# Layer 3 attention of a four-layer audio tower: first batch in halves, a written order for GpSimd, side work by a step table, exponential table loaded early

## The chip, the cores and the metric

The kernel runs on one core of a Trainium2 chip. A core has TensorE (PE, matmuls and transposes; its weight loads are listed as PEld), VectorE (DVE), ScalarE (ACT), GpSimd (POOL) and SyncE (SP, which only issues transfers here). Each takes its instructions strictly in order, and they wait for each other by semaphores. The metric is the device time of one execution in microseconds (us); lower is better.

## The reference, cut to what matters

```python
h = tok(x)                                     # (4, 746, 128)
h = h + L0_attn(layernorm(h)); h = h + L0_ffn(layernorm(h))
h = h + L1_attn(layernorm(h)); h = h + L1_ffn(layernorm(h))
h = h + L2_attn(layernorm(h)); h = h + L2_ffn(layernorm(h))     # 16 experts, 2 for each token
h = h + L3_attn(layernorm(h)); h = h + L3_ffn(layernorm(h))

def L3_attn(x, W_qk, W_v, b_v):
    scores = einsum('bid,de,bje->bij', x, W_qk, x) / sqrt(128)
    scores = scores + (j - i) * 0.5
    scores = where(j > i, -inf, scores)
    attn = softmax(scores)
    v = einsum('bjd,ed->bje', x, W_v) + b_v
    return einsum('bij,bje->bie', attn, v)
```

The layer norm has no weights: (x - mean) / sqrt(var + 1e-5) over the 128 features of each row.

## The kernel before, in words

The four batches have 746 rows each, held as NT = 6 tiles of 128 rows, 24 tiles in all (`h`, `xn`). The whole program is one stream of work per engine; the change lies in the stage between the last expert block of layer 2 and the start of layer 3's mixture, which is layer 3's attention.

**What comes in.** The expert blocks of layer 2 have written their results to memory (`ys`). For each tile and each of its two experts GpSimd issues one indirect transfer that fetches 128 rows of `ys` into `yg` (L1315, `gather_results`); 48 such requests for the four batches. A half is three tiles, so six requests, and has a semaphore of its own. VectorE then adds them into `h`, weighted by the gates (`combine`, L2296, six instructions per half).

**The norm of a batch** ("A3" ahead of attention, "F3" ahead of the mixture) runs over three engines: VectorE takes statistics of six tiles (`tile_stats` L1869, `variances` L1879 and L1881, together the "stats"), GpSimd raises the variance to the power -0.5 (`rsqrt`, L1323, here "the root"), VectorE writes the normalized rows `xn` (`norm_result`, L1887, "the rows"), TensorE transposes them (`norm_turn`, L486, "the turn") into the PSUM tiles `turn[0]` and `turn[1]`, one for each half, and ScalarE copies them to `xT`. `NORMS` (L41) is the one list that says in which order the norms go through the engines, and `norm_count` (L57) turns it into counts to wait for. GpSimd also adds the value bias to `h` once a batch's rows are written (`shift`, L1333).

**Attention.** `project3(b, 0)` makes the queries of batch b (two matmuls of 384 columns, to `turn[0]`, `turn[1]`), `project3(b, 1)` its values (called keys in the new code; six matmul groups, half 0 to `turn[0]`, half 1 to `turn[1]`). Then a pipeline of steps, s = 6b + t for tile t of batch b (L1046 on TensorE, L1705 on ScalarE, L2470 on VectorE). In step s TensorE computes the scores of tile s (`scores3`, to `wide[s % 2]`), the side work of the step, transposes the probabilities of step s-2 (`turn_rows`) and multiplies those of step s-3 with the values (`values3`, to `accs`). The mask is causal, so tile t needs t+1 key tiles: steps grow from t = 0 to t = 5. VectorE takes the negated maximum (L2475), ScalarE the exponential with its row sum (`exp`), VectorE the reciprocal (L2480), and at last VectorE adds the scaled result to `h` (L2489).

**What sets the order.** The engines have the same list of steps, and side work is hung into it by `STREAM["A3"]` (L95) and `side_jobs`: for batch q of "A3" stats in step 6(q-1)+2, rows in +3, the turn in +4. For "F3" stats, rows and turn come in steps 6(q+1)+4, +5, +7. The queries of the next batch are made in step 6(q-1)+5, its values in 6q. Its halves are added in steps 6(q-1) and +1 (L2481). Batch 0 is done whole ahead of step 0. GpSimd's order (`norms`, L1336): the requests of batch 0 (12) and of half 0 of batch 1 (6), root A3,0, half 1 of batch 1 (6), shift 0, half 0 of batch 2 (6), root A3,1, half 1 of batch 2, shift 1, half 0 of batch 3, root A3,2, half 1 of batch 3, shift 2, root F3,0, root A3,3, shift 3, root F3,1, `shared_inputs(0)` (three additions for the mixture, L1399 to L1401), root F3,2.

SyncE's queue holds the load of layer 3's expert weights, which waits until all of layer 2's results are added (L1202), then the rows `xn` of each "F3" batch to memory (L1174).

Of the kernel before, what the change touches and what calls it, by code (L numbers as in the profile page):

```python
# [60 lines left out]


# [32 lines left out]
STREAM = {"A1": ((9, 10, 11), (1, 2, 4)), "A2": ((3, 4, 6, 7, 8), (0, 1, 2)), "A3": ((4, 5, 7), (2, 3, 4))}  # L95
# [47 lines left out]
def build(nc, a, xs_dram, ys_dram, out):  # L143
    ctx = ExitStack()
    with ctx:
# [305 lines left out]
        def _(pe):  # L451
# [28 lines left out]
            def norm_turn(stage, b):  # L480

                for half in range(2):
                    pe.wait_ge(xn_ready, 2 * norm_count(stage, b) - 1 + half)
# [520 lines left out]
            def project3(b, what):  # L1004
                if what == 0:
                    turned("A3", b)
                for half in range(2):
                    opened(turn[half])
                    if what == 0:
                        ins = mm(turn[half].t[:, 0:HALF], W["wqk3"][:, :], xs(b, half * HALF, HALF))  # L1010
                    else:
                        for j in range(3):
                            ins = mm(turn[half].t[:, j * P:(j + 1) * P], xs(b, (3 * half + j) * P, P), W["wv3"][:, :])
                    filled(turn[half], ins, ("A3" + "uv"[what], b, half))

            def scores3(b, t):
                if t == 0:
                    for half in range(2):
                        moved("A3u", b, half)
# [10 lines left out]
            def values3(b, t):  # L1030
                if t == 0:
                    for half in range(2):
                        moved("A3v", b, half)
# [8 lines left out]
            norm_turn("A3", 0)  # L1042
            for what in range(2):
                project3(0, what)
            pe.wait_ge(consts_ready, 5)
            for s in range(NTT + 3):  # L1046
                if s < NTT:
                    scores3(*divmod(s, NT))
                if s % NT == NT - 1 and s < NTT - NT:
                    project3(s // NT + 1, 0)  # L1050
                if s % NT == 0 and 0 < s < NTT:
                    project3(s // NT, 1)
                side_turns("A3", s)
# [4 lines left out]
                if s >= 3:  # L1058
                    values3(*divmod(s - 3, NT))

# [79 lines left out]
        def _(sp):  # L1140
# [30 lines left out]
            def tokens_out(i, b):  # L1171

                sp.wait_ge(xn_ready, 2 * norm_count(f"F{i}", b))
# [55 lines left out]
        def _(pl):  # L1229
# [80 lines left out]
            def gather_results(m, b, halves=(0, 1)):  # L1310

                for i in halves:
                    for k in range(m.k):
                        for g in half_tiles(m, b, i):
                            pl.indirect_dma_start(yg[:, k + 2 - m.k, g, :], None, ys_dram[0:m.blocks * P, :],  # L1315
                                                  bass.IndirectOffsetOnAxis(ap=pos_i[:, k, g:g + 1].bitcast(U32), axis=0),
                                                  bounds_check=m.blocks * P - 1, oob_is_err=False)\
                              .then_inc(yg_in[m.name, b, i], 16)

            def rsqrt():  # L1320
                rn[0] += 1
                pl.wait_ge(var_ready, rn[0])
                pl.tensor_tensor(rstd[:, :], ve[:, :], nhalf[:, :], ALU.pow).then_inc(rstd_ready, 1)  # L1323

            def shift(layer, b):

                pl.wait_ge(xn_ready, 2 * norm_count(f"A{layer}", b))
                if layer == 1:
                    pl.wait_ge(*free_of["bpo1",])
                if layer == 2:  # L1330
# [3 lines left out]
                                 ALU.add).then_inc(shifted, 1)  # L1334

            def norms(layer):  # L1336
# [6 lines left out]
                if layer:  # L1343
                    results_out(m)
                    gather_results(m, 0)
                if layer == 3:
                    gather_results(m, 1, (0,))
# [11 lines left out]
                for what, b in NORMS:  # L1359
                    if what[1] == str(layer):  # L1360
                        if (what, b) == ("F3", B - 1):
                            continue
                        rsqrt()
                        if (what, b) == ("F3", 1):
                            shared_inputs(0)
                        if layer == 3 and what[0] == "A" and b + 1 < B:
                            gather_results(m, b + 1, (1,))
# [4 lines left out]
                        if layer == 3 and what[0] == "A" and b + 2 < B:  # L1372
                            gather_results(m, b + 2, (0,))
# [79 lines left out]
        def _(act):  # L1453
# [9 lines left out]
            def norm_turn(stage, b):  # L1463
                for half in range(2):
# [224 lines left out]
            def project3(b, what):  # L1689
                for half in range(2):  # L1690
                    if what == 0:
                        evac(turn[half], ("A3u", b, half), uT3[:, b % 2, half * HALF:(half + 1) * HALF], turn[half].t[:, 0:HALF],
                             scale=P ** -0.5)
                    else:
                        evac(turn[half], ("A3v", b, half), flat(v3[:, b % 2, 3 * half:3 * half + 3, :]), turn[half].t[:, 0:HALF])
# [6 lines left out]
            norm_turn("A3", 0)  # L1702
            for what in range(2):
                project3(0, what)
            for s in range(NTT + 3):  # L1705
                if s % NT == NT - 1 and s < NTT - NT:
                    project3(s // NT + 1, 0)
# [985 lines left out]
```

## Time and profile before

| | us |
|---|---|
| median of three runs | 1734.11 (1728.97 to 1737.76) |
| the profiled execution | 1731.37 |
| its span in the trace | 1729.6 |
| the stage: first request to the last of VectorE's additions | 1226.27 to 1344.87 |
| TensorE busy over the span | 1398.0 (81%) |
| VectorE | 1109.7 (64%) |
| ScalarE | 774.0 (45%) |
| GpSimd | 464.2 (27%) |

Times in the trace are counted from the start of the span. An engine's busy time is that of its instructions; a matmul's end is modelled, and one with 128x128 float32 shows twice in the count since it goes through in two passes. The granted clock (PEclk) is 1.00 at 2.4 GHz and 0.50 at 1.2 GHz.

### The profile page before, as it was taken

The numbers are of one execution on the slowest core, as the hardware profiler recorded it, in microseconds if no ns is written. First come the engines' busy times: TensorE is split into PE (matmuls) and PEld (weight loads), VectorE is DVE, ScalarE is ACT, GpSimd is POOL, SyncE is SP. The second block draws the span as 40 slices with busy tenths as digits, with TensorE's granted clock in tenths as the row PEclk, the third lists the DMA queues.
The fourth block names the chain that finished last, engine by engine and source line by source line (L and its number), as shares of the span: only waits on it lengthen the run. The fifth ranks groups of instructions, "written<-read, shape, count | busy, mean of one in ns | idle before, by whom it ended". The sixth has DMA issues, their size and how long they took to land.

```text
span 1729.6 us, 40608 instructions
## 1 busy us (share of the span) xinstructions
PE 1398.0 (81%) x15056; PEld 1009.6 (58%) x15056; DVE 1109.7 (64%) x2932; ACT 774.0 (45%) x1991; POOL 464.2 (27%) x458
## 2 busy tenths in 40 slices
PE   3899999989974958894947883699389778899896
PEld 2455555555553946673935562699267435688754
DVE  3698988989865426665437876555367143478757
ACT  1555555555521525561315551365145222478711
POOL 4000000000002542200751100355573024434274
PEclk8899999999995979896978996699699889999998
DMA  5324232323304210222215001123114000012221
GB/s 89 88 52 94 69 81 57 94 58 83 73 23 132 69 34 11 56 106 74 63 32 183 10 19 47 38 70 70 45 42 144 19 1 1 20 49 60 48 56 52
DMA packets 99474, 104.27 MB, mean 60 GB/s; under 512 B 18390, under 2 KB 77063, under 8 KB 98773
## 3 DMA queue, kind: packets, MB, share of 16 engines
q1 hardware_dynamic: 89365, 81.36, 17.9%
q0 software_dynamic: 9920, 20.34, 5.1%
q8 instruction: 126, 2.06, 0.5%
q14 instruction: 63, 0.52, 0.1%
HBM read 52.26 MB, written 18.31 MB: 41 GB/s over the span
## 4 chain that ended last, share of the span: by engine, by line
PE 60%; DVE 19%; issue 8%; ACT 6%; POOL 4%; DMA 2%; SPq 1%; ACTq 0%; POOLq 0%; DVEq 0%
PE wide L478 28%; PE accs L478 14%; PE turn L478 12%; POOL shared L1315 3%; ACT shared L1459 3%; DVE shared L2011 2%; DVE attn_w L2036 2%; ACT shared L1798 2%; DVE shared L2239 1%; PE turn L486 1%; DVE xn L1887 1%; PE turn L536 1%; DVE st L1869 1%; DVE nm L2430 1%; PE turn L746 1%
## 5 line engine op out<-in xcount | busy, mean ns | idle before, releaser
L478 PE MATMUL wide<-shared 128*128 128x128 f32 (+2 forms) x3104 | 431.6, 360 | 33.7 <-ACT shared L1459 20.2
L478 PEld LDWEIGHTS wide<-shared 128*128 128x128 f32 (+2 forms) x3104 | 273.0, 180 | 131.3 <-issue 72.6
L478 PE MATMUL accs<-shared 128*128 (+6 forms) x2762 | 274.0, 265 | 59.2 <-DVE shared L2188 47.2
L478 PEld LDWEIGHTS accs<-shared 128*128 128x128 f32 (+2 forms) x2762 | 250.3, 171 | 71.0 <-issue 43.4
L1298 POOL DMA_INDIRECT shared<-xs,idx x172 | 177.0, 1029 | 284.3 <-PE turn L746 150.8
L1459 ACT ACTIVATE shared<-wide,attn_w 128x746 f32<-128x746 f32 x192 | 169.4, 882 | 187.0 <-DVE attn_w L2036 186.8
L1323 POOL TENSOR_TENSOR rstd<-ve,nhalf 128x6 f32<-128x6 f32 x35 | 46.9, 1341 | 727.8 <-DVE ve L1881 715.6
L2036 DVE TENSOR_REDUCE attn_w<-wide 128x1 f32<-128x746 f32 x192 | 177.3, 924 | 59.7 <-PE wide L478 58.3
L1459 ACT ACTIVATE shared<-wide,shared 128x128 f32<-128x128 f32 x564 | 158.0, 376 | 104.2 <-PE wide L478 70.7
L2011 DVE STREAM_TRANSPOSE shared<-shared 128x768 f32<-128x768 f32 x192 | 185.5, 966 | 0.0
L1315 POOL DMA_INDIRECT shared<-ys,pos_i x138 | 142.3, 1031 | 92.6 <-issue 39.2
L1459 ACT ACTIVATE shared<-turn 128x384 f32<-128x384 f32 (+4 forms) x218 | 95.9, 460 | 49.7 <-PE turn L478 26.3
L486 PE MATMUL turn<-ident,xn 128*128 128x128 f32 x180 | 34.2, 326 | 99.4 <-issue 51.9
L486 PEld LDWEIGHTS turn<-ident,xn 128*128 128x128 f32 x180 | 23.3, 163 | 112.7 <-issue 70.7
L2224 DVE COPY shared<-shared 128x512 f32 x116 | 50.4, 435 | 59.0 <-issue 49.0
L1459 ACT ACTIVATE xT<-turn 128x384 f32<-128x384 f32 (+1 forms) x60 | 27.4, 482 | 124.6 <-PE turn L486 124.1
L478 PE MATMUL turn<-shared,w_sh 32*64 32x192 f32 x1536 | 74.6, 331 | 6.7 <-DVE h L1971 5.3
L2239 DVE TENSOR_SCALAR shared<-wide,shared 128x128 f32<-128x128 f32 x224 | 63.1, 344 | 25.8 <-ACT shared L1798 24.1
L1459 ACT ACTIVATE shared<-wide,nm 128x746 f32<-128x746 f32 (+3 forms) x72 | 57.0, 796 | 43.0 <-DVE nm L2430 33.0
L478 PEld LDWEIGHTS turn<-shared,w_sh 32*64 32x64 f32 x1536 | 57.0, 133 | 30.2 <-issue 25.6
L478 PE MATMUL accs<-shared,w_sh 32*64 32x192 f32 x1536 | 74.4, 332 | 0.0
L478 PE MATMUL accs<-shared,attn_w 32*64 32x192 f32 x1536 | 73.8, 328 | 0.4 <-issue 0.4
(318 smaller groups left out, 2406.2 us busy)
## 6 DMA issues: line engine op xcount, KB each, us to landing
attn_w<-attn_w SPq DMA_DIRECT2D x128, 96.0 KB, 2.1
w_sh<-attn_w SPq DMA_DIRECT2D x128, 96.0 KB, 2.1
ys<-shared SPq DMA_DIRECT2D x172, 64.0 KB, 1.5
shared<-in_L2w SPq DMA_DIRECT2D x32, 256.0 KB, 5.3
shared<-shared SPq DMA_DIRECT2D x30, 192.0 KB, 3.0
xs<-xn SPq DMA_DIRECT2D x14, 384.0 KB, 2.8
shared<-in_L3w SPq DMA_DIRECT2D x20, 256.0 KB, 5.7
shared<-in_L0w SPq DMA_DIRECT2D x16, 256.0 KB, 5.6
```

The lines of the kernel that those rows point to most:

```text
L478: return pe.matmul(o, l, r, start=start, stop=stop)
L486: ins = pe.transpose(turn[half].t[:, j * P:(j + 1) * P], xn[:, b * NT + 3 * half + j, :], ident[:, :])
L536: ins = pe.transpose(turn[half].t[:, (j - 3 * half) * P:(j - 3 * half + 1) * P], src[:, j * P:(j + 1) * P], ident[:, :])
L1298: pl.indirect_dma_start(xg[:, j % XG, :], None, xs_dram, bass.IndirectOffsetOnAxis(ap=idx[:, j:j + 1].bitcast(U32), axis=0), bounds_check= ...
L1315: pl.indirect_dma_start(yg[:, k + 2 - m.k, g, :], None, ys_dram[0:m.blocks * P, :], bass.IndirectOffsetOnAxis(ap=pos_i[:, k, g:g + 1].bitc ...
L1323: pl.tensor_tensor(rstd[:, :], ve[:, :], nhalf[:, :], ALU.pow).then_inc(rstd_ready, 1)
L1459: ins = act.activation(dst, src, func, **kw)
L1798: ins = act.activation(e3[:, j % 2, c, :], wide[j % 2].t[:, 0, c * P:(c + 1) * P], ACT.Exp, bias=bias[:, c, j:j + 1])
L2011: dve.transpose(pT0[:, n % 2, r % 2, r // 2, :], p0[:, g % 2, :]).then_inc(turned0, 1)
L2036: dve.tensor_reduce(nm0[:, n % 2, r:r + 1], wide[g % 2].t[:, :, 0:SC], AX.XY, ALU.max, negate=True).then_inc(max_ready, 1)
L2224: dve.tensor_copy(w1c[:, s % 2, :], w[:, bass.ds(e, 1), 0:4 * P].rearrange("p a c -> p (a c)"))\
L2239: ins = dve.tensor_scalar(r3[:, c, :], wide[j % 2].t[:, 0, c * P:(c + 1) * P], biasm[:, c, j:j + 1], -1.0, ALU.add, ALU.max)
```

## The change

A table `side3(s)` says for layer 3 which side work each step has, in place of `STREAM["A3"]` and of the conditions in the three loops, and `NORMS3` and `rows_done` count the norms of layer 3 in their new order. Batch 0 is done by halves: half 0 ahead of step 0 and the rest within steps 0 to 3. Batch 1 has its stats, rows and turn in step 5 and its queries and values in step 6. For batches 2 and 3 half 0 is added in step 6(q-1)+1, half 1 and the stats in +3, rows and turn in +4, queries in +5, values in 6q. The values' half 0 goes to `turn[1]` and half 1 to `turn[0]`. GpSimd's requests, roots and shifts stand in one written order (`norms3`), with `shared_inputs(0)` after the root of F3,2. ScalarE runs one exponential on a single column of `ident` at the start of the stage, into a sum that is overwritten later.

```diff
+NORMS3 = [("A3", 0), ("A3", 1)]
+for _q in range(2, B):
+    NORMS3 += [("A3", _q), ("F3", _q - 2)]
+NORMS3 += [("F3", B - 2), ("F3", B - 1)]
+def rows_done(stage, b, half):
+    if stage[1] == "3":
+        return 2 * (norm_count("A3", 0) - 1) + 2 * NORMS3.index((stage, b)) + 1 + half
+    return 2 * norm_count(stage, b) - 1 + half
+def side3(s):
+    jobs = [("u", "A3", 0, (0,), 0), ("v", "A3", 0, (0,), 1),
+            ("add", "A3", 0, (1,), 1), ("stats", "A3", 0, (1,), 1), ("rows", "A3", 0, (1,), 2), ("late turn", "A3", 0, (1,), 2),
+            ("u", "A3", 0, (1,), 3), ("v", "A3", 0, (1,), 3),
+            ("add", "A3", 1, (0,), 3), ("add", "A3", 1, (1,), 5), ("stats", "A3", 1, (0, 1), 5), ("rows", "A3", 1, (0, 1), 5),
+            ("late turn", "A3", 1, (0, 1), 5), ("u", "A3", 1, (0, 1), 6), ("v", "A3", 1, (0, 1), 6)]
+    for q in range(2, B):
+        m = NT * (q - 1)
+        jobs += [("add", "A3", q, (0,), m + 1), ("add", "A3", q, (1,), m + 3), ("stats", "A3", q, (0, 1), m + 3),
+                 ("rows", "A3", q, (0, 1), m + 4), ("turn", "A3", q, (0, 1), m + 4),
+                 ("u", "A3", q, (0, 1), m + 5), ("v", "A3", q, (0, 1), m + 6)]
+    for q in range(B - 1):
+        m = NT * (q + 1)
+        jobs += [("stats", "F3", q, (0, 1), m + 4), ("rows", "F3", q, (0, 1), m + 5), ("turn", "F3", q, (0, 1), m + 7)]
+    return [job for *job, at in jobs if at == s]
...
-STREAM = {"A1": ((9, 10, 11), (1, 2, 4)), "A2": ((3, 4, 6, 7, 8), (0, 1, 2)), "A3": ((4, 5, 7), (2, 3, 4))}
+STREAM = {"A1": ((9, 10, 11), (1, 2, 4)), "A2": ((3, 4, 6, 7, 8), (0, 1, 2))}
...
TensorE
+            def keys3(b, halves):
+                for half in halves:
+                    opened(turn[1 - half])
+                    for j in range(3):
+                        ins = mm(turn[1 - half].t[:, j * P:(j + 1) * P], xs(b, (3 * half + j) * P, P), W["wv3"][:, :])
+                    filled(turn[1 - half], ins, ("A3v", b, half))
...
-            norm_turn("A3", 0)
-            for what in range(2):
-                project3(0, what)
+            norm_turn("A3", 0, (0,))
             pe.wait_ge(consts_ready, 5)
             for s in range(NTT + 3):
+                for what, stage, q, halves in side3(s):
+                    if what == "u" and s % NT in (0, 3):
+                        queries3(q, halves)
                 if s < NTT:
                     scores3(*divmod(s, NT))
-                if s % NT == NT - 1 and s < NTT - NT:
-                    project3(s // NT + 1, 0)
-                if s % NT == 0 and 0 < s < NTT:
-                    project3(s // NT, 1)
-                side_turns("A3", s)
+                for what, stage, q, halves in side3(s):
+                    if what == "u" and s % NT not in (0, 3):
+                        queries3(q, halves)
+                    if what == "v":
+                        keys3(q, halves)
+                    if what == "turn":
+                        norm_turn(stage, q, halves)
                 if 2 <= s < NTT + 2:
                     b, t = divmod(s - 2, NT)
                     moved("S3", b, t)
                     turn_rows(p3[:, t % 3, :], ("T3", b, t), t + 1)
                 if s >= 3:
                     values3(*divmod(s - 3, NT))
+                for what, stage, q, halves in side3(s):
+                    if what == "late turn":
+                        norm_turn(stage, q, halves)
...
GpSimd
+            def norms3(m):
+                def gather(q, *places):
+                    if q < B:
+                        for t in places:
+                            gather_tiles(m, q, t // 3, (q * NT + t,))
+                gather(0, 0, 1, 2, 3)
+                rsqrt(slice(0, 3))
+                gather(0, 4, 5)
+                gather(1, 0, 1)
+                rsqrt(slice(3, NT))
+                gather(1, 2)
+                shift(3, 0)
+                gather(1, 3, 4, 5)
+                gather(2, 0, 1)
+                rsqrt()
+                gather(2, 2)
+                shift(3, 1)
+                gather(2, 3, 4, 5)
+                for q in range(2, B):
+                    gather(q + 1, 0, 1)
+                    rsqrt()
+                    gather(q + 1, 2)
+                    rsqrt()
+                    shift(3, q)
+                    gather(q + 1, 3, 4, 5)
+                rsqrt()
+                shared_inputs(0)
...
ScalarE
-            norm_turn("A3", 0)
-            for what in range(2):
-                project3(0, what)
+            act.activation(ssum[:, 0, 0:1], ident[:, 0:1], ACT.Exp)
+            norm_turn("A3", 0, (0,))
...
VectorE
-            combine_before("A3", 0)
-            norm(0)
+            def side3_norms(s):
+                for what, stage, q, halves in side3(s):
+                    if what == "add":
+                        combine(MIXES[2], q, h, gw, halves)
+                    if what == "stats":
+                        if stage == "F3":
+                            for name, t in last_adds["3"]:
+                                moved(name, q, t)
+                        half_stats(q, halves)
+                    if what == "rows":
+                        norm_result(q, range(3 * halves[0], 3 * halves[-1] + 3))
+            combine(MIXES[2], 0, h, gw, (0,))
+            half_stats(0, (0,))
+            norm_result(0, range(3))
...
-                if s < NTT - NT and s % NT < 2:
-                    combine(MIXES[2], s // NT + 1, h, gw, (s % NT,))
-                side_norms("A3", s)
+                side3_norms(s)
```

On VectorE the side work of a step comes after the maximum of the step's scores and the reciprocal, and ahead of the addition of step s-3, before as after.

## Rows read from the trace of the kernel before

**Rows 1.** The chain that ended last, in order of time: two of GpSimd's pieces.

```profile
1250.96 1.12 POOL shared L1315
...
1258.61 1.82 POOL h L1333
```

**Rows 2.** Busy time by stretch: the steps of batch 1 (PE, PEld, DVE, ACT, POOL, PEclk, DMA).

```profile
1279.00:1298.20 19.20, 18.51 (x123) 14.26 (x123) 14.60 (x62) 10.23 (x28) 13.89 (x14) 1.00 0.15 39
```

**Rows 3.** GpSimd's timeline: start, duration, instruction, idle time before and its releaser.

```profile
1226.27 0.99 POOL L1315 DMA_INDIRECT shared<-ys,pos_i  x1 [15.29 <-DVE nm L2464]
...
1249.40 1.36 POOL L1323 TENSOR_TENSOR rstd<-ve,nhalf 128x6 f32<-128x6 f32 x1
...
1289.05 1.35 POOL L1323 TENSOR_TENSOR rstd<-ve,nhalf 128x6 f32<-128x6 f32 x1 [1.90 <-DVE ve L1881]
...
1300.01 1.35 POOL L1323 TENSOR_TENSOR rstd<-ve,nhalf 128x6 f32<-128x6 f32 x1
```

**Rows 4.** VectorE's timeline ahead of step 0.

```profile
1235.28 1.72 DVE L2296 SCALAR_TENSOR_TENSOR h<-shared,gw,h 128x128 f32<-128x128 f32 x6 [9.78 <-DMA shared<-ys,pos_i]
...
1250.80 1.62 DVE L1887 TENSOR_SCALAR xn<-h,mv,rstd 128x128 f32<-128x128 f32 x6 [3.88 <-POOL rstd L1323]
```

**Rows 5.** TensorE's timeline, steps 0 to 6.

```profile
1251.76 1.62 PE L486 MATMUL turn<-ident,xn 128*128 128x128 f32 x6 [29.32 <-issue]
...
1258.70 0.27 PE L478 MATMUL wide<-wmask,ident 128*128 128x128 bf16 x2
...
1270.57 0.55 PE L486 MATMUL turn<-ident,xn 128*128 128x128 f32 x3 [3.24 <-DVE xn L1887]
...
1279.05 0.28 PE L478 MATMUL wide<-wmask,ident 128*128 128x128 bf16 x2
```

**Rows 6.** ScalarE's timeline, step 0.

```profile
1259.41 1.28 ACT L1459 ACT_TABLE_LOAD   x1
```

**Rows 7.** VectorE's timeline, steps 8 to 11.

```profile
1286.95 1.26 DVE L1869 BATCH_NORM_STATS2 st<-h 128x6 f32<-128x128 f32 x6
...
1288.79 0.17 DVE L1881 TENSOR_SCALAR ve<-mv 128x6 f32<-128x6 f32 x1
...
1289.13 0.68 DVE L2475 TENSOR_REDUCE nm<-wide 128x1 f32<-128x512 f32 x1
...
1290.50 1.63 DVE L1887 TENSOR_SCALAR xn<-h,mv,rstd 128x128 f32<-128x128 f32 x6 [0.62 <-POOL rstd L1323]
...
1301.47 1.63 DVE L1887 TENSOR_SCALAR xn<-h,mv,rstd 128x128 f32<-128x128 f32 x6 [4.86 <-POOL rstd L1323]
```

**Rows 8.** TensorE's timeline, steps 10 to 13.

```profile
1291.41 0.55 PE L486 MATMUL turn<-ident,xn 128*128 128x128 f32 x3 [0.35 <-DVE xn L1887]
...
1298.64 1.50 PE L478 MATMUL turn<-w_wv,xT 128*128 128x128 f32 x12
1300.15 1.02 PE L536 MATMUL turn<-ident,shared 128*128 128x128 f32 x5
...
1304.46 0.52 PE L486 MATMUL turn<-ident,xn 128*128 128x128 f32 x3 [1.43 <-ACT shared L1459]
```

**Rows 9.** Busy time and granted clock by stretch after TensorE's idle 3.24 us.

```profile
1272.00:1273.00 1.00, 1.00 (x6) 1.00 (x6) 0.34 (x2) 0.70 (x2) 0.70 (x2) 0.50 0.17 45
...
1275.00:1276.00 1.00, 1.00 (x5) 0.60 (x4) 0.00 (x0) 0.00 (x0) 0.93 (x1) 0.92 0.24 66
```

**Rows 10.** Timelines of GpSimd, VectorE and TensorE, steps 17 and 23 to 25.

```profile
1318.51 1.45 POOL L1399 TENSOR_TENSOR attn_w<-xT 128x754 f32<-128x754 f32 x1
...
1318.65 4.96 DVE L1887 TENSOR_SCALAR xn<-h,mv,rstd 128x128 f32<-128x128 f32 x6
...
1338.01 1.62 DVE L1887 TENSOR_SCALAR xn<-h,mv,rstd 128x128 f32<-128x128 f32 x6 [0.33 <-POOL rstd L1323]
...
1340.02 0.82 PE L486 MATMUL turn<-ident,xn 128*128 128x128 f32 x6
```

**Rows 11.** Instructions of one line: ScalarE's first use of layer 3's expert weights.

```profile
L1787 ACT ACTIVATE shared<-shared x56: 629/630/682, 1490.6 to 1630.6; 128x512 f32 x56
```

More of the change, by code:

```diff
@@ L478, in mm, with norm_turn @@
                 return pe.matmul(o, l, r, start=start, stop=stop)
-            def norm_turn(stage, b):
-                for half in range(2):
-                    pe.wait_ge(xn_ready, 2 * norm_count(stage, b) - 1 + half)
+            def norm_turn(stage, b, halves=(0, 1)):
+                for half in halves:
+                    pe.wait_ge(xn_ready, rows_done(stage, b, half))
                     opened(turn[half])
@@ L1030, in values3 @@
             def values3(b, t):
-                if t == 0:
-                    for half in range(2):
-                        moved("A3v", b, half)
+                if t % 3 == 0:
+                    moved("A3v", b, t // 3)
                 moved("T3", b, t, 0)
@@ L1344, in norms @@
                     results_out(m)
+                if layer == 3:
+                    norms3(m)
+                    return
+                if layer:
                     gather_results(m, 0)
-                if layer == 3:
-                    gather_results(m, 1, (0,))
                 if layer == 1:
@@ L1371, in norms @@
                             shift(layer, b)
-                        if layer == 3 and what[0] == "A" and b + 2 < B:
-                            gather_results(m, b + 2, (0,))
             def distances():
@@ L1461, in evac, with norm_turn @@
                     ins.then_inc(ring.free, 1)
-            def norm_turn(stage, b):
-                for half in range(2):
+            def norm_turn(stage, b, halves=(0, 1)):
+                for half in halves:
                     n = HALF if half == 0 else T - HALF
@@ L1688, in _, with queries3, keys3 @@
             act.wait_ge(stage_done, 7)
[L1689 to L1695, printed above, removed]
+            def queries3(b, halves):
+                for half in halves:
+                    evac(turn[half], ("A3u", b, half), uT3[:, b % 2, half * HALF:(half + 1) * HALF], turn[half].t[:, 0:HALF],
+                         scale=P ** -0.5)
+            def keys3(b, halves):
+                for half in halves:
+                    evac(turn[1 - half], ("A3v", b, half), flat(v3[:, b % 2, 3 * half:3 * half + 3, :]),
+                         turn[1 - half].t[:, 0:HALF])
             def probs_turned3(b, t, half):
@@ L1720, in _ @@
                     probs_turned3(*divmod(s - 2, NT), 1)
+                for what, stage, q, halves in side3(s):
+                    if what == "late turn":
+                        norm_turn(stage, q, halves)
             act.wait_ge(loaded["mix3"], n_loads["mix3"])
@@ L1874, in norm_stats, with variances, norm_result @@
                 variances()
-            def variances():
+            def variances(tiles=range(NT)):
                 settle()
-                for t in range(NT):
+                for t in tiles:
                     ins = dve.bn_aggr(mv[:, t, :], st[:, t, :])
                 then(ins)
-                dve.tensor_scalar(ve[:, :], mv[:, :, 1], EPS, None, ALU.add).then_inc(var_ready, 1)
-            def norm_result(b, tiles=range(NT)):
-                if 0 in tiles:
+                part = slice(tiles[0], tiles[-1] + 1)
+                dve.tensor_scalar(ve[:, part], mv[:, part, 1], EPS, None, ALU.add).then_inc(var_ready, 1)
+            def norm_result(b, tiles=range(NT), first=True):
+                if first:
                     rsqrt_var()
@@ L2464, in _, with half_stats @@
             dve.memset(nm[:, :, :], 0.0).then_inc(stage_done, 1)
-            combine_before("A3", 0)
-            norm(0)
+            def half_stats(b, halves):
+                tiles = range(3 * halves[0], 3 * halves[-1] + 3)
+                tile_stats(b, tiles, h)
+                variances(tiles)
+            def side3_norms(s):
+                for what, stage, q, halves in side3(s):
+                    if what == "add":
[10 more added lines that the diff above has]
+            norm_result(0, range(3))
             for s in range(NTT + 3):
```

61 lines of the change are left out of this document (26 added, 35 removed).

## The prediction

> **What bounds the stage now.** I read the chain that ended last, in order of time, then the timelines of the four engines between 1226 and 1345 us, then busy time and granted clock by short stretches. The chain runs through GpSimd from the first request on [rows 1]: the stage begins with requests at 1226.27 and the first root starts only at 1249.40, behind 18 of them, so a request costs 23.13 / 18 = 1.30 us with the gap after it [rows 3]. VectorE had been adding since 1235.28 and then sat idle 3.88 us for that root; its rows start at 1250.80 [rows 4], TensorE's transposes at 1251.76 and the first scores at 1258.70 [rows 5]. That is 32 us in which TensorE does next to nothing. From step 6 on (1279.05) TensorE sets the pace: 18.51 us busy in 19.20 [rows 2]. So time is to be had at the head of the stage, and whatever makes TensorE wait after 1279 is paid in full. Outside this stage no instruction changes.
>
> **Head: first scores earlier.** The first six requests are the same as before, so half 0 of batch 0 is added at 1235.28 and done 1.72 later [rows 4]. Six tiles of stats take 2.01 us (1286.95 to 1288.96 [rows 7]), three about 1.2; the root takes 1.36 and some 0.1 to be seen: the rows start near 1239.7. From rows to scores it was 7.90 us (1250.80 to 1258.70), with both halves, two queries and all values in it; with half 0's turn and query alone I take 4.8, which lies between half of it and all of it. First scores near 1244.5, 14.2 earlier. ScalarE's table load of 1.28 us [rows 6], now run while ScalarE idles, is part of this lead and no gain of its own.
>
> **Head: what is left at step 6.** Step 3 needs half 1: its six requests end two later than the first root, the rest are in place at about 1246.2, VectorE adds them behind the maximum of step 1, and with stats (1.2) the second root starts near 1250.4. Rows 1251.8, turn 1252.8, query, copy: step 3's scores near 1256.5. Batch 1's requests: the last is the 24th. 23 pitches are 29.9 us; the two roots add 2.5 beyond the gaps in which they stand, the shift (1.82 [rows 1]) 1.7, GpSimd's waits for the two halves' stats 2.4: it goes out at 1262.8. The sixth request went out at 1226.27 + 6.5 = 1232.8 and was used at 1235.28, 2.5 later, so batch 1 is complete at 1265.3. TensorE ends step 5's scores at about 1266.0 by then. In step 5 stands the whole chain, queued on VectorE behind the maximum: maximum and reciprocal 1.1, adding half 1 1.7, stats 2.0, root 1.5, and 0.9 from rows to turn (1250.80 to 1251.76, 1290.50 to 1291.41 [rows 7, 8]): turn near 1273.3, with TensorE idle some 6 us ahead of it. Turn, copy and two queries at half clock, which I put at 4.4, bring the scores of step 6 to 1277.7. Before, they stood at 1279.05. Of 14.2 us **1.3 are left**. Bounds: 3.6 if VectorE is free as soon as the data is there, and -2 (a loss) if step 3 to 5 come 3 later.
>
> **Steps 10 and 16: the norm of the next batch one step later.** Before, the stats of batch 2 were in step 8 and the rows ready as TensorE came to the turn of step 10, which waited 0.35 us at 1291.41 [rows 8]. Now half 1 is added in step 9, behind the maximum that started at 1289.13 [rows 7]. From there: maximum and reciprocal 0.8 (0.68 of it in the row), adding 1.7 [rows 4], stats 2.0, 1.54 from their end to the rows (1288.96 to 1290.50), 0.9 to the turn: 6.9 us, so the turn is at 1296.1 in place of 1291.41, **4.7 later**. TensorE was done with step 10's scores at 1291.06, the turn's start less its wait; all that follows the turn stands behind it in order: paid in full. Step 16 is the same again: +9.4 for both. The lower end is 0, if work that I took as done was still queued on TensorE; the upper 12, if GpSimd's requests hold the root too (the root of batch 2 has ten requests, a shift and a root more behind the previous one; I find GpSimd free at 1290.4 and stats ready at 1293).
>
> **Clock.** An idle stretch of 3.24 us ahead of 1270.57 [rows 5] was followed by a granted clock of 0.50, 1.2 GHz, at 1272 and 0.92 at 1275 [rows 9]: about 3.2 us at half speed, 1.6 lost. Two new idle stretches of about 5 us: +3.2, between 0 and twice that. The one before step 6 had such a drop before too.
>
> **Values in swapped PSUM tiles.** Before, the transposes at 1300.15 followed the value matmuls at 1298.64 (1.50) without a gap [rows 8], since `turn[0]` had been emptied during half 1. Now half 1 is in `turn[0]` itself, the transposes' first tile, and must be copied first: 0.49 and the semaphores, 0.6. Three batches: +1.8, between 0 and 2.4.
>
> **Root of F3,0.** It stood behind six requests and a shift, so VectorE idled 4.86 us until 1301.47 [rows 7] with the next maximum behind, and TensorE idled 1.43 at 1304.46 [rows 8]. Now two requests stand before it: -1.6 with small waits beside it; at most -4.9.
>
> **`shared_inputs(0)`.** Before, it ran beside the rows of F3,1, and these took 4.96 us in place of 1.63 [rows 10]; TensorE had other work then. Now it follows the root of F3,2, exactly beside the rows of step 23, when little is left to cover it. The rows started at 1338.01, and the second half's transpose came 0.7 after they were done [rows 10]: 3.3 - 0.7 = +2.6, on the path to the end. The Trainium skill, SBUF — State Buffer, in its sections on the shared port pair, says that VectorE and GpSimd hold a common port pair exclusively for a whole instruction and that issue order decides which of them blocks. The trace's 4.96 agrees with GpSimd being first. By that rule, with VectorE first, GpSimd would wait instead and this term be nearly 0, the sum 2.6 less.
>
> **Nothing for the rest.** The load of layer 3's experts waits for the last adding, now in step 15, some 10 us later in time, but is first used at 1490.6 [rows 11]. The rows to memory stand behind it on SyncE and are needed later still.
>
> **Sum.** -1.3 + 9.4 + 3.2 + 1.8 - 1.6 + 2.6 = +14.1 us on the profiled execution's 1731.37: 1745.5. Its median of runs stands 2.7 higher, at 1734.11, and the runs spread by 9; I forecast 1747. A measurement of this kernel tells about 0.5%, 8.7 us, from no change.
>
> **Rivals.**
> - **The lead is kept (faster).** Place: the turns of steps 5 and 10. If TensorE, not VectorE, is behind there, so that rows stand ready, step 6 comes 3.6 earlier, steps 10 and 16 cost nothing, and VectorE's whole 4.86 is won: -8.5, less the swapped tiles, about 1725, or lower by the rest of the 14.2. It decides if VectorE's chain of 6.9 fits beside TensorE's work up to the turn, which in the trace was done 1.9 us after that chain's start (1289.13 to 1291.06). Against it is in-order VectorE, whose chain can't begin before step 9's scores exist. 0.13.
> - **Partly covered, no change.** Clock stays up, VectorE holds the port pair first, head at -3.6: -3.6 + 9.4 + 1.8 - 1.6 = +6.0, 1737 to 1740. 0.17.
> - **Requests hold it up further.** The stage is bound by GpSimd, with its waits for stats now inside the order: batch 2 and 3's roots late too, +12 and two more drops: about +20, 1754. 0.12.
> - **The table load does not stay away:** a copy in between loads another table and the first exponential loads again. Before, copies and exponentials alternated with one load, so I don't expect it; it would cost 1.28 under cover. In the cases above.
>
> **Chances.** The forecast with its like, 0.58, and the third rival give slower by over 0.5% 0.70; within 0.17; faster 0.13. The range leaves out the faster case and the far end of the third rival: 1729 to 1756.
>
> **What would show it.** Right: first scores at 1244 to 1245; step 6's scores within 2 us of 1279; TensorE idle about 5 us ahead of the turns of steps 10 and 16, released by the rows, with the granted clock at 0.5 after it; a gap of 0.6 before the transposes of steps 6, 12, 18; rows of about 5 us in step 23; no table load between the first query copy and the first exponential. Wrong: step 6 before 1275, or turns in steps 10 and 16 that wait under 1 us.

## The result and the profile after

Over seven runs of each kernel the median went from 1732.89 us (1728.97 to 1737.76) to 1746.45 us (1742.33 to 1751.56): a ratio of 1.0082 with a 95% interval of 1.0066 to 1.0098, **slower by 13.6 us or 0.8%**. The profiled execution after took 1748.83 us (span 1747.1), 17.5 more than that of before.

Only part of the 17.5 is the change. The first request of the stage starts at 1228.82 in place of 1226.27 [rows 3], behind the same code; in the profiles of this study it stands anywhere between 1226.09 and 1231.45. So all comparisons below are made on the **stage**: from the first request to the end of the last of VectorE's additions. It was 118.60 us and is 133.44, **+14.84**. The stage repeats closely: in the ten profiles with the new head (this one and nine of the experiments) the first scores come 17.72 to 17.81 us after the first request, and where nothing on the path differs (here, without the early exponential, with `shared_inputs(0)` earlier) the turns and scores from step 10 to 18 agree within 0.05. So where an experiment has a single run, its stage is what is read. GpSimd's timeline after, with two of its roots (times in us, duration, instruction, idle time before and its releaser):

```profile
1228.82 1.00 POOL L1356 DMA_INDIRECT shared<-ys,pos_i  x1 [15.29 <-DVE nm L2536]
...
1240.98 0.89 POOL L1364 TENSOR_TENSOR rstd<-ve,nhalf 128x3 f32<-128x3 f32 x1 [2.06 <-DVE ve L1953]
...
1289.84 1.00 POOL L1356 DMA_INDIRECT shared<-ys,pos_i  x1 [0.30 <-issue]
1293.70 1.35 POOL L1364 TENSOR_TENSOR rstd<-ve,nhalf 128x6 f32<-128x6 f32 x1 [2.87 <-DVE ve L1953]
```

The first root now waits for VectorE, not for 18 requests as in [rows 3]. The one of batch 2, at 1293.70, also waits for VectorE, 2.87 us: the requests ahead of it ended at 1290.84. TensorE's timeline after, answering to [rows 5, 8]:

```profile
1246.61 0.39 PE L510 MATMUL wide<-wmask,ident 128*128 128x128 bf16 x2 [0.58 <-ACT shared L1524]
...
1274.40 1.67 PE L518 MATMUL turn<-ident,xn 128*128 128x128 f32 x6 [6.09 <-DVE xn L1959]
1275.97 2.46 PE L510 MATMUL turn<-xT,w_wqk 128*128 128x384 f32 x4
1278.27 0.28 PE L510 MATMUL wide<-wmask,ident 128*128 128x128 bf16 x2
1278.38 0.44 PE L510 MATMUL wide<-xT,shared 128*128 128x128 f32 x2
1279.02 1.60 PE L510 MATMUL turn<-w_wv,xT 128*128 128x128 f32 x12 [0.19 <-ACT shared L1524]
1281.29 0.74 PE L568 MATMUL turn<-ident,shared 128*128 128x128 f32 x5 [0.67 <-ACT shared L1524]
...
1296.08 1.67 PE L518 MATMUL turn<-ident,xn 128*128 128x128 f32 x6 [4.95 <-DVE xn L1959]
...
1305.27 0.28 PE L510 MATMUL wide<-wmask,ident 128*128 128x128 bf16 x2
...
1324.28 1.67 PE L518 MATMUL turn<-ident,xn 128*128 128x128 f32 x6 [4.95 <-DVE xn L1959]
...
1333.03 0.27 PE L510 MATMUL wide<-wmask,ident 128*128 128x128 bf16 x2
```

The first scores (1246.61) stand 17.79 after the first request, where they stood 32.43 after it. The three later `128x128 bf16` rows are the scores of steps 6, 12 and 18, and each is preceded by a turn that waited for VectorE's rows: 6.09, 4.95, 4.95 us. The busy time by stretch, step 6 to step 12 (columns as in [rows 2], which is the same stretch of before):

```profile
1278.27:1305.27 27.00, 21.13 (x122) 16.02 (x121) 16.09 (x67) 10.07 (x26) 18.98 (x18) 0.87 0.13 33
```

27.00 us where it was 19.20, with the mean clock at 0.87. Laid out by marks, in us from the first request of each profile:

| mark | before | after | what the step added |
|---|---|---|---|
| scores of step 0 | 32.43 | 17.79 | -14.64 |
| scores of step 6 | 52.78 | 49.45 | lead now 3.33 |
| turn of step 10 | 65.14 | 67.26 | +5.45: stall 4.95 - 0.35, tiles 0.85 |
| scores of step 12 | 71.98 | 76.45 | +2.35: half clock |
| turn of step 16 | 87.04 | 95.46 | +3.95: stall 4.95 - 0.32, tiles 0.87, root F3,0 -1.55 |
| scores of step 18 | 93.88 | 104.21 | +1.91: half clock |
| last addition | 118.60 | 133.44 | +4.51: tiles 0.66, rows of step 23 3.85 |

The stalls are read from the rows (the turns of steps 10 and 16 waited 0.35 and 0.32 us before). The tiles are the new gaps of 0.67 and some 0.2 us around the value matmuls, in the last row the 0.66 that an experiment below gives. The -1.55 and the 3.85 are what is left over in their rows of the table.

**The stall.** VectorE's timeline after shows why the turn of step 10 waits:

```profile
1289.11 0.69 DVE L2565 TENSOR_REDUCE nm<-wide 128x1 f32<-128x512 f32 x1 [0.89 <-PE wide L510]
...
1289.91 1.67 DVE L2368 SCALAR_TENSOR_TENSOR h<-shared,gw,h 128x128 f32<-128x128 f32 x6
1291.61 1.26 DVE L1940 BATCH_NORM_STATS2 st<-h 128x6 f32<-128x128 f32 x6
...
1295.16 1.63 DVE L1959 TENSOR_SCALAR xn<-h,mv,rstd 128x128 f32<-128x128 f32 x6 [0.49 <-POOL rstd L1364]
```

The maximum of step 9, the adding of half 1, the stats, the root and the rows follow each other, with VectorE idle for only 0.49 us, for the root: 6.97 us from 1289.11 to TensorE's turn at 1296.08. TensorE had work for 2.0 of them.

**The clock.** Busy time and granted clock (the column before the last two) in stretches of 1 us after that stall:

```profile
1296.00:1297.00 1.00, 0.92 (x4) 0.66 (x5) 1.00 (x6) 0.00 (x0) 0.69 (x2) 0.50 0.03 8
...
1300.00:1301.00 1.00, 1.00 (x3) 0.29 (x2) 0.00 (x0) 0.00 (x0) 1.00 (x2) 0.50 0.00 0
1301.00:1302.00 1.00, 1.00 (x4) 0.67 (x3) 0.00 (x0) 0.00 (x0) 0.93 (x1) 0.62 0.00 0
1302.00:1303.00 1.00, 1.00 (x4) 0.57 (x3) 0.40 (x1) 0.00 (x0) 0.90 (x1) 1.00 0.00 0
```

0.50 (1.2 GHz) from 1296, full clock at 1302. So the stall is charged a second time.

**The tail.** GpSimd and VectorE in step 23, and TensorE's turn of step 25, three timelines of the kernel after:

```profile
1351.45 1.44 POOL L1464 TENSOR_TENSOR attn_w<-xT 128x754 f32<-128x754 f32 x1
...
1351.58 4.96 DVE L1959 TENSOR_SCALAR xn<-h,mv,rstd 128x128 f32<-128x128 f32 x6 [0.33 <-POOL rstd L1364]
...
1355.83 0.55 PE L518 MATMUL turn<-ident,xn 128*128 128x128 f32 x3 [2.06 <-DVE xn L1959]
```

The rows took 4.96 us in place of 1.62 [rows 10]; `shared_inputs(0)` had started 0.13 before them. Three of the six rows took 1.39 to 1.48 us, each about as long as one of GpSimd's three additions (1.44), and the other three 0.34.

### The profile page after: what moved, and what is told of

Same layout as the page of the kernel before. It is cut to its first block, busy times and chain, and to the rows that moved or that the text cites. A ratio compares the mean times of both kernels' runs of the same rounds, so it can differ in the third digit from the quotient of the medians.

```text
span 1747.1 us, 40606 instructions
## 1 busy us (share of the span) xinstructions
PE 1414.2 (81%) x15044; PEld 1021.6 (58%) x15056; DVE 1111.6 (64%) x2933; ACT 774.7 (44%) x1992; POOL 464.9 (27%) x459
## 3 DMA queue, kind: packets, MB, share of 16 engines
q8 instruction: 126, 2.06, 0.5%
## 4 chain that ended last, share of the span: by engine, by line
PE 61%; DVE 18%; issue 9%; ACT 5%; POOL 4%; DMA 1%; SPq 1%; ACTq 0%; DVEq 0%; POOLq 0%
PE wide L510 29%; PE accs L510 15%; PE turn L510 12%; POOL shared L1356 3%; ACT shared L1524 3%; DVE shared L2083 2%; DVE attn_w L2108 2%; ACT shared L1869 2%; PE turn L518 1%; DVE shared L2311 1%; DVE xn L1959 1%; PE turn L568 1%; DVE st L1940 1%; DVE nm L2502 1%; DVE shared L2255 1%
## 5 line engine op out<-in xcount | busy, mean ns | idle before, releaser
L510 PE MATMUL wide<-shared 128*128 128x128 f32 (+2 forms) x3104 | 436.2, 363 | 32.4 <-ACT shared L1524 18.7
L1364 POOL TENSOR_TENSOR rstd<-ve,nhalf 128x6 f32<-128x6 f32 (+1 forms) x36 | 47.3, 1315 | 751.8 <-DVE ve L1953 738.6
L510 PE MATMUL turn<-shared,attn_w 32*64 32x192 f32 x1536 | 73.4, 327 | 0.5
```

The source lines that it names most:

```text
L510: return pe.matmul(o, l, r, start=start, stop=stop)
L1364: pl.tensor_tensor(rstd[:, part], ve[:, part], nhalf[:, part], ALU.pow).then_inc(rstd_ready, 1)
```

## Experiments

Each is the kernel after with one edit, unless it says otherwise. "Stage" is that of its profiled execution, as above.

**One step earlier.** Adding of half 1 and stats of batches 2 and 3 in step 6(q-1)+2, rows in +3.

```diff
-        jobs += [("add", "A3", q, (0,), m + 1), ("add", "A3", q, (1,), m + 3), ("stats", "A3", q, (0, 1), m + 3),
-                 ("rows", "A3", q, (0, 1), m + 4), ("turn", "A3", q, (0, 1), m + 4),
+        jobs += [("add", "A3", q, (0,), m + 1), ("add", "A3", q, (1,), m + 2), ("stats", "A3", q, (0, 1), m + 2),
+                 ("rows", "A3", q, (0, 1), m + 3), ("turn", "A3", q, (0, 1), m + 4),
```

> The changed kernel with half 1 and the stats of batches 2 and 3 in step 6(q-1)+2 and the rows in +3, the turn still in +4. Theory (VectorE's chain of maximum, adding, stats, root and rows is too late for the turn): TensorE's idle 4.95 us ahead of the turns of steps 10 and 16 falls under 1 us, the granted clock stays up there, and the stage (first request to last addition, 133.4 us in the changed kernel) gets 11 to 14 shorter, 120 to 122. Rival (the requests hold the roots up): the idle time stays above 3 us, since the requests are in the same order, and the stage stays above 127.

Measured: 1738.91 us median of ten runs, ratio to the kernel before 1.0036 (1.0023 to 1.0048); stage 126.98, so -6.46. The direction held, the size did not: the turns still waited 2.38 and 2.06 us, and a clock at half speed still followed (8.52 and 8.35 us from turn to scores, 6.84 before). VectorE, ahead of the turn of step 10:

```profile
1284.81 1.66 DVE L2368 SCALAR_TENSOR_TENSOR h<-shared,gw,h 128x128 f32<-128x128 f32 x6 [0.37 <-DMA shared<-ys,pos_i]
1286.51 1.26 DVE L1940 BATCH_NORM_STATS2 st<-h 128x6 f32<-128x128 f32 x6
```

Half 1 is still added in the step of the stats, where before it had been added a step ahead of them, and the adding itself waited 0.37 for its data. So moving both by a step takes away about half of the stall. Moving the adding further up is not what removes the rest: the second try below does it, and its turns still wait 2.55 and 1.78 us, since the data then comes too late.

**Values back in their tiles.** Half 0 to `turn[0]`, half 1 to `turn[1]`, on TensorE and ScalarE.

```diff
-                    opened(turn[1 - half])
+                    opened(turn[half])
...
-                    filled(turn[1 - half], ins, ("A3v", b, half))
+                    filled(turn[half], ins, ("A3v", b, half))
```

> The changed kernel with the values' half 0 in turn[0] and half 1 in turn[1] as before. Theory: the gap of 0.67 us ahead of the transposes of steps 6, 12 and 18 and the one of 0.2 ahead of the value matmuls go, the stage gets 2.0 to 2.7 shorter than 133.4. Rival (the gap is cover for other work and comes back elsewhere): under 1.0.

Measured: one run of 1741.62, stage 129.49 (-3.95), more than expected. The gap of 0.67 and the 0.19 ahead of it are gone in steps 6, 12 and 18, and so is one in step 3, which I had not priced: 0.87, 0.80, 0.84 and 0.66, 3.17 in all, read from the marks. The other 0.78 is the clock's: from turn to scores it took 8.10 and 8.66 in steps 10 and 16 (9.19 and 8.75 after), but 0.40 more ahead of step 6.

**`shared_inputs(0)` earlier.** Behind the requests of batch 3, ahead of the root A3,3, where VectorE is not at the rows of step 23.

```diff
                     gather(q + 1, 3, 4, 5)
+                    if q == 2:
+                        shared_inputs(0)
                 rsqrt()
-                shared_inputs(0)
```

> The changed kernel with shared_inputs(0) ahead of the root of A3,3, while GpSimd is idle. Theory (port pair held by GpSimd beside the rows of step 23): rows of step 23 take 1.6 in place of 4.96, TensorE's idle 2.06 ahead of the turn of step 25 and the half clock after it go, the stage gets 3 to 4.5 shorter. Rival: VectorE's adding beside the three additions is slowed instead and delays the chain of step 15, gain under 1.5.

Measured: 1743.98, stage 129.60 (-3.84), as expected. VectorE's rows of step 23:

```profile
1351.30 1.63 DVE L1960 TENSOR_SCALAR xn<-h,mv,rstd 128x128 f32<-128x128 f32 x6 [0.33 <-POOL rstd L1364]
```

1.63 in place of 4.96, no idle time at the turn of step 25, and no drop of the clock behind it. Behind the scores of step 18 the stage is 3.80 shorter, so the tail's 3.85 is this block. The block itself has only moved: beside the three additions in their new place VectorE's adding of six took 4.04 us in place of 1.67, and the turn of step 16 came no later for it (95.42 for 95.46). VectorE, and GpSimd at the same time:

```profile
1310.87 4.04 DVE L2369 SCALAR_TENSOR_TENSOR h<-shared,gw,h 128x128 f32<-128x128 f32 x6
...
1311.67 1.64 POOL L1465 TENSOR_TENSOR attn_w<-xT 128x754 f32<-128x754 f32 x1 [2.24 <-ACT xT L1525]
```

**TensorE kept busy in the stall.** Seven matmuls of 384 columns into `turn[0]` ahead of the turns of steps 10 and 16. They are extra work; what they write is overwritten.

```diff
                     if what == "turn":
+                        if stage == "A3":
+                            opened(turn[0])
+                            for _ in range(7):
+                                mm(turn[0].t[:, 0:HALF], W["wqk3"][:, :], xs(q - 1, 0, HALF))
```

> The changed kernel with seven idle matmuls of 384 columns ahead of the turns of steps 10 and 16, into turn[0], overwritten by the transposes: TensorE is busy while it waits. Theory (the idle stretch also costs clock): granted clock 1.0 throughout steps 10 to 12 and 16 to 18, the turn at the same time or up to 0.5 later, turn to step 12's scores 6.9 to 7.4 us in place of 9.2, the stage 3 to 4.5 shorter. Rival (the clock costs nothing on the path): the stage within 1 us of 133.4.

Measured: 1742.29, stage 129.44 (-4.00), as expected. TensorE's timeline:

```profile
1288.81 4.68 PE L510 MATMUL turn<-xT,w_wqk 128*128 128x384 f32 x14
1293.91 0.55 PE L518 MATMUL turn<-ident,xn 128*128 128x128 f32 x3 [0.42 <-DVE xn L1963]
```

The turn comes at 67.29 from the first request, 67.26 without the extra work: it hides in the stall. From turn to scores it then takes 6.84 both times, as before the change, with the granted clock at 1.00 throughout. Busy time and granted clock from the first turn to the scores of step 12:

```profile
1293.91:1300.75 6.84, 6.55 (x36) 4.35 (x36) 5.46 (x24) 3.99 (x9) 5.23 (x5) 1.00 0.07 20
```

That is the clock's part alone: 2.35 + 1.91 = 4.26, and useless work buys it back (the stage keeps 4.00 of it; the last stretch came out 0.23 longer).

**The late norm alone, in the kernel before.** Nothing of the change but the steps: for batches 2 and 3 half 0 is added in 6(q-1)+1, half 1 and stats in +3, rows and turn in +4.

```diff
+        if stage == "A3" and what == "A3" and q >= 2:
+            jobs += [(phase, what, q) for phase, x in ((0, 3), (1, 4), (2, 4)) if at == x]
+            continue
...
-                if s < NTT - NT and s % NT < 2:
-                    combine(MIXES[2], s // NT + 1, h, gw, (s % NT,))
+                late3 = {0: (1, 0), 1: (1, 1), 7: (2, 0), 9: (2, 1), 13: (3, 0), 15: (3, 1)}
+                if s in late3:
+                    combine(MIXES[2], late3[s][0], h, gw, (late3[s][1],))
```

> The kernel before with one thing of the change alone: batches 2 and 3 have half 0 added in step 6(q-1)+1, half 1 in +3, stats in +3, rows and turn in +4; requests, head, PSUM tiles and shared_inputs as before. Theory: TensorE waits 4.9 us at the turns of steps 10 and 16 and runs on at half clock, stage 118.6 plus 10 to 14. Rival (it takes the new order of requests for the loss): the wait at the turns under 3 us, plus under 6.

Measured: 1744.24, stage 129.12, +10.52 on the kernel before. TensorE's turn of step 10 (the second waited 4.91):

```profile
1297.61 1.68 PE L489 MATMUL turn<-ident,xn 128*128 128x128 f32 x6 [4.94 <-DVE xn L1890]
```

The stalls are 9.2 more, turn to scores takes 7.90 and 8.23 (+2.4), and 1.06 of the old idle 1.43 [rows 8] goes: 10.5. The stall needs neither the new head nor GpSimd's new order.

**Without the early exponential.**

```diff
-            act.activation(ssum[:, 0, 0:1], ident[:, 0:1], ACT.Exp)
```

> The changed kernel without the early exponential. Theory: the table load comes back ahead of the first exponential and delays it by 1.1 to 1.3 us, and the stage stays within 0.5 of 133.4, since step 3 waits for the second half's rows anyway. Rival (the early load is worth its 1.28 us at the end): the stage 1.0 or more longer.

Measured: 1747.40, stage 133.38 (-0.06). The load is back, ScalarE's timeline:

```profile
1246.23 1.28 ACT L1524 ACT_TABLE_LOAD   x1 [1.06 <-PE wide L510]
1247.53 0.37 ACT L1524 ACTIVATE shared<-wide,nm 128x128 f32<-128x128 f32 x1
```

It runs in part beside the matmuls and the maximum, and the first exponential starts 20.10 us after the first request in place of 19.07: 1.03 late, near the 1.1 to 1.3 expected. Of this 0.19 is left at the second half's turn, and nothing at the scores of step 6 (49.45 both times).

**The three edits together**: one step earlier, tiles back, and `shared_inputs(0)` ahead of the root of F3,2.

```diff
-                rsqrt()
                 shared_inputs(0)
+                rsqrt()
```

> The changed kernel with three edits together: half 1 and stats of batches 2 and 3 one step earlier and their rows too, the values' halves in turn[0] and turn[1] as before, shared_inputs(0) ahead of the root of F3,2. Theory (the loss is the sum of these three, which alone gave 6.5, 3.9 and 3.8 us): stage 118 to 121, ratio to the kernel before 0.999 to 1.002. Rival (they cover one another): stage above 123.

Measured: 1732.26 median of ten, ratio 0.9997 (0.9984 to 1.0009); stage 119.67, as expected. The single gains, 6.46 + 3.95 + 3.84 = 14.25, nearly add up to the 13.77 here: **these three edits take back 13.8 of the 14.84**. They don't undo the late norm whole: the head is 3.8 ahead at step 6 (48.97 against 52.78), and turns that wait 2.90 and 2.63 eat that lead, so the kernel is no faster than before. The adding of half 1 of batch 2 here waited 0.88 us for its data.

**Using the lead, first try.** Tiles back and `shared_inputs(0)` as in the last one; for batches 2 and 3 both halves added in step 6(q-1)+1, stats in +2, rows in +3; the last requests of a batch ahead of the shift.

```diff
-        jobs += [("add", "A3", q, (0,), m + 1), ("add", "A3", q, (1,), m + 3), ("stats", "A3", q, (0, 1), m + 3),
+        jobs += [("add", "A3", q, (0,), m + 1), ("add", "A3", q, (1,), m + 1), ("stats", "A3", q, (0, 1), m + 2),
```

> The head of the change with the side work of batches 2 and 3 nearly as before: half 0 and half 1 added in step 6(q-1)+1, stats in +2, rows in +3, turn in +4; the requests of a batch's last three tiles ahead of the shift; values' tiles as before; shared_inputs(0) ahead of the root of F3,2. Theory (the head is worth 3.3 us at step 6 and everything else was loss): TensorE waits under 1 us at the turns of steps 10 and 16, stage 113.5 to 116.5, ratio 0.997 to 0.9995. Rival (two batches' rows can't be had in time with requests that start with halves): waits above 2 us, stage 118 or more.

Measured: 1735.68 median of twelve, ratio 1.0015 (1.0002 to 1.0028); stage 121.57. Missed. VectorE, and GpSimd at the same time:

```profile
1282.21 5.26 DVE L2367 SCALAR_TENSOR_TENSOR h<-shared,gw,h 128x128 f32<-128x128 f32 x12
...
1282.42 1.81 POOL L1374 TENSOR_TENSOR h<-h,w_bv 128x768 f32<-128x768 f32 x1
```

Twelve additions in one piece took 5.26 us where six take 1.67: the first of them took 2.18 us, until 0.16 after the end of GpSimd's shift, and the others about 0.35. TensorE's work with the values and its scores waited behind them (0.64 and 0.62), and its turns 2.02 and 1.79.

**Second try.** The same with half 0 added in 6(q-1), half 1 in +1, as in the kernel before.

```diff
+        jobs += [("add", "A3", q, (0,), m), ("add", "A3", q, (1,), m + 1), ("stats", "A3", q, (0, 1), m + 2),
```

> The previous version of the head (rows of batches 2 and 3 in +3, last requests ahead of the shift, values' tiles as before, shared_inputs ahead of the root of F3,2) with half 0 added in step 6(q-1), in which VectorE idles, and half 1 in +1. Theory (there the adding of twelve in one step, 5.26 us beside the shift, made the turns late by 2.0 and 1.8 us): x12 falls apart, turns of steps 10 and 16 wait under 1 us, stage 115.5 to 118, ratio 0.997 to 1.000. Rival (the arrival of the requests holds the turns): waits 1.5 us or more, stage 119 or more.

Measured: 1732.24 median of twelve, ratio 1.0001 (0.9990 to 1.0013); stage 118.65. Missed: the rival came nearer. VectorE's addings of half 1 of batches 2 and 3, and GpSimd's last request ahead of the first of them:

```profile
1281.43 1.00 POOL L1356 DMA_INDIRECT shared<-ys,pos_i  x1 [0.30 <-issue]
...
1284.13 1.69 DVE L2367 SCALAR_TENSOR_TENSOR h<-shared,gw,h 128x128 f32<-128x128 f32 x6 [2.04 <-DMA shared<-ys,pos_i]
...
1306.51 1.69 DVE L2367 SCALAR_TENSOR_TENSOR h<-shared,gw,h 128x128 f32<-128x128 f32 x6 [2.90 <-DMA shared<-ys,pos_i]
```

Now the data is late, and VectorE, with the next maximum behind it, waits for GpSimd's requests, which went out one behind the other with the usual 0.30 us between them from 1272.04 on. TensorE's turns waited 2.55 and 1.78.

**Third try.** Beside that, half 1 and stats of batch 1 in step 4, and its last requests ahead of shift 0.

```diff
-            ("add", "A3", 1, (0,), 3), ("add", "A3", 1, (1,), 5), ("stats", "A3", 1, (0, 1), 5), ("rows", "A3", 1, (0, 1), 5),
+            ("add", "A3", 1, (0,), 3), ("add", "A3", 1, (1,), 4), ("stats", "A3", 1, (0, 1), 4), ("rows", "A3", 1, (0, 1), 5),
```

> best_c with batch 1's half 1 and stats in step 4 and its last requests ahead of the shift. Theory (with the turn of step 5 bound by VectorE behind step 5's maximum and by requests): that turn 0.5 to 1.5 us earlier than in best_c and the stage 0.5 to 1.5 shorter. Rival (the shift now holds up step 3's addition, and VectorE in order behind it): no gain, within 0.5.

Measured: 1731.21 median of ten, ratio 0.9989 (0.9975 to 1.0004), stage 118.42: 0.23 less than the second try, not clearly faster than the kernel before. The turn of step 5 came 0.30 earlier (44.41 for 44.71). Missed too, and by what its rival said: the addition of step 3 now waits for the shift, with the next maximum behind it.

```profile
1268.39 0.35 DVE L2575 SCALAR_TENSOR_TENSOR h<-accs,rs,h 128x128 f32<-128x128 f32 x1 [2.37 <-POOL h L1374]
```

## Why the prediction came out as it did

The direction and the total held: +14.1 worked out, +14.84 in the stage and +13.6 between the medians, 1746.45 for 1747. Not all of its steps did; four were mis-sized, and that the total came out near is in part luck: I had the lead at step 6 too small by 2.0 us, and the losses of the clock (by 1.1), the tiles (0.6) and `shared_inputs(0)` (1.25) too small as well. The 1747 itself was not worked out: from 1734.11 the sum gives 1748.2, and the median of the kernel before came out at 1732.89.

- **First scores: held.** -14.2 predicted, -14.6 measured. The root of three tiles took 0.89 us, not the 1.36 of six. The table load is no part of this lead: without the early exponential the first scores come at 17.80.
- **What is left at step 6: right mechanism, too small.** -1.3 predicted, -3.3 measured, near the 3.6 of my upper bound. From the first request, TensorE ended step 5's scores at 38.4, where I had 39.7; the chain from there was as worked out (7.16 from the maximum to the turn); turn to scores took 3.87 and not 4.4. The lead shrinks from 14.6 to 3.3 in six steps. In this trace the adding of half 1 of batch 1 (1268.31) did not wait for its data but stood behind the maximum of step 5, which had waited 1.43 us for TensorE's scores. The third try moved it a step up, and its requests too, and won 0.30. How much the requests alone would allow is not shown.
- **Steps 10 and 16: held.** +9.4 predicted, 4.60 + 4.63 = +9.2 measured, released by VectorE's rows both times; the chain was 6.97 for my 6.9. The late norm alone in the kernel before repeats it (4.94 and 4.91). The lower bound of 0 and the rival of a lead that is kept fall with it: TensorE did not have the work.
- **Clock: too small.** +3.2 predicted from [rows 9], 2.35 + 1.91 = +4.26 measured, and shown by the extra matmuls that take it away. The half clock lasted longer than the one that I had read it from (over 5 us after the turn of step 10).
- **Swapped tiles: too small.** 0.6 each predicted, 0.85, 0.87 and 0.66 measured, +2.4 for +1.8, plus a fourth in step 3 that hides in the head. I had counted the second copy only; the first value matmul waits as well, 0.19.
- **Root of F3,0: the number held, its cause only in part.** -1.6 predicted, -1.55 left over in the table: VectorE's idle time ahead of these rows is gone, and TensorE's 1.43 behind it. But the late norm alone took away 1.06 of the 1.43 with the root in its old place and VectorE still idle for 3.80 us ahead of these rows, since TensorE came there later. So no more than some 0.5 us is left for the root's new place.
- **`shared_inputs(0)`: right mechanism, too small.** +2.6 predicted, +3.85 measured. I had subtracted cover; in fact the turn stalled 2.06 us and the clock fell behind it (0.69, 0.50, 0.50, 0.61 from 1356 to 1360, some 1.7 us). A stall's second price, which I had charged in steps 10 and 16, belonged here too. VectorE's rows start 0.13 after GpSimd's addition and take 4.96 in place of 1.63, three of them as long as one addition of GpSimd. The Trainium skill (SBUF — State Buffer, Who interferes with whom) says that who issues first blocks the other, and this agrees with the side of that rule on which the sum was made. Whether the order is what decides is not shown here: in the first try VectorE's addition of 2.18 us starts at 1282.21, 0.21 ahead of the shift that it seems to wait for, and no run shows GpSimd held up for long.
- **Table load: held.** No load between the first query copy and the first exponential; without the early exponential the stage is 0.06 shorter, so keeping the load off the path was worth nothing here.
- **Requests hold it up further: not in this kernel, but in its successors.** Here the root of batch 2 waited for VectorE with GpSimd idle 2.87. As soon as VectorE's order is mended, it waits for the data of the requests: 0.37 us with one step earlier, 0.88 with the three edits, 2.04 and 2.90 in the second try. That rival named the next bound, not this one.

What this adds up to: the change wins 3.3 us by step 6 and pays 18.2 afterwards (9.2 + 4.3 + 2.4 + 3.9, less 1.55). The edits that take back most of the payments give the time of before and no more: each of them leaves waits of 1.8 to 2.9 us at the turns of steps 10 and 16. That GpSimd's requests are what keeps the lead from lasting is shown only for the halves that VectorE waits for in the second try; a kernel with faster requests was not tried.

## To carry to other kernels

A lead won at the head of a pipeline is worth what is left of it at the first point where something slower (here VectorE's in-order chain of 7.16 us in step 5) sets the time; follow it to that point before counting it. When side work is hung on steps by a table, what must be compared is the length of its chain on the in-order engine, from the result that it queues behind to its consumer (6.9 us), with the work that the consumer still has (2.0). And a stall of TensorE can cost its clock as well, here between 0 and 2.4 us, which even matmuls of no use can save.

## What the runs showed of the hardware

**The clock does not follow the length of an idle stretch.** In the second try the turn of step 10 came after 2.55 us of idle time and the clock stayed at 1.00 (6.84 from turn to scores); that of step 16 came after 1.78 us and the clock fell (8.42). Busy time and granted clock of that kernel, around the first and the second:

```profile
1290.00:1291.00 1.00, 0.00 (x0) 0.00 (x0) 0.14 (x1) 0.44 (x2) 0.81 (x2) 1.00 0.26 66
...
1292.00:1293.00 1.00, 0.78 (x7) 0.43 (x5) 1.00 (x5) 0.49 (x1) 0.69 (x2) 1.00 0.25 66
...
1313.00:1314.00 1.00, 0.39 (x3) 0.31 (x3) 1.00 (x6) 0.00 (x0) 0.00 (x0) 1.00 1.01 325
...
1315.00:1316.00 1.00, 1.00 (x7) 1.00 (x6) 0.96 (x5) 0.73 (x2) 0.00 (x0) 0.50 1.13 349
```

With the three edits together, 2.90 us of idle time brought no drop (6.84), 2.63 us one (8.04). And the same idle time of 2.38 us ahead of the turn of step 10 was followed by no drop in the third try and by one with one step earlier. Busy time and granted clock from turn to scores, third try and then one step earlier:

```profile
1294.69:1301.53 6.84, 6.56 (x35) 4.34 (x36) 6.47 (x28) 4.00 (x9) 3.72 (x5) 1.00 0.07 20
...
1290.97:1299.49 8.52, 8.24 (x35) 5.33 (x36) 6.61 (x28) 4.05 (x9) 5.49 (x5) 0.80 0.05 16
```

What decides stays open; after a stall the price was between 0 and 2.4 us.

**Additions of VectorE slow down beside GpSimd's shift.** The twelve of the first try took 5.26 us, 1.9 more than twice six of 1.67, with a shift of 1.81 inside them; nearly all of it is in one addition of 2.18. The block can be put where it costs nothing, as with `shared_inputs(0)` earlier: 4.04 us for six, and no later turn.
